# First attention: maxima scores from 64 rows of the array, two heads at once, with three banks for maxima and three for transposed scores

### What is the reference?

```python
q = q.reshape(b, t, 2 * HEADS, half).transpose(0, 2, 1, 3)
k = k.reshape(b, n, 2 * HEADS, half).transpose(0, 2, 1, 3)
v = v.reshape(b, n, HEADS, dh).transpose(0, 2, 1, 3)
lam = jnp.exp(jnp.sum(lambda_q1 * lambda_k1)) - jnp.exp(jnp.sum(lambda_q2 * lambda_k2)) + LAMBDA_INIT
scale = 1.0 / jnp.sqrt(jnp.float32(half))
att = jax.nn.softmax(jnp.einsum('bhtd,bhnd->bhtn', q, k) * scale, axis=-1)
att = att.reshape(b, HEADS, 2, t, n)
att = att[:, :, 0] - lam * att[:, :, 1]
out = jnp.einsum('bhtn,bhnd->bhtd', att, v)
...
x = x + jnp.tanh(g_xattn[0]) * out
```

### What does the change do?

`score_a` multiplies 64 rows instead of 128: head 0 or 1 of a group in the lower half of the partitions and head 2 or 3 in the upper one, two heads in turn, for each of two query tiles. There are three single banks for maxima, handed over one at a time, and three single banks for transposed scores, in place of two pairs; ScalarE's exp is issued for each head alone. To leave two banks for the products, two groups share a bank half: the weights of `times_v` are 18 columns wide (zeros and v, or v and zeros, read from a wider `vp`, and no longer from a copy in `vbuf`), and the results are saved, turned and combined twice a batch instead of four times.

```diff
-        BANK_A, BANK_B, BANK_O = (0, 1), (2, 4), (6, 7)
+        BANK_A, BANK_B, BANK_O = (0, 1, 2), (3, 4, 5), (6, 7)
+VPAIR = 2 * VCOLS
+HEAD_ORDER = (0, 2, 1, 3)
-SAVE_LAG, TURN_LAG, COMBINE_LAG = 7, 9, 9
+SAVE_LAG, TURN_LAG, COMBINE_LAG = 11, 13, 13
-        LATE_BANKS = (2, 3, 4, 5, 7)
+        LATE_BANKS = (3, 4, 5, 7)
...
+            v_wide = vp[:, 0:TILES * HEADS_A * VPAIR].rearrange("p (a c) -> p a c", c=VPAIR)
+            nc.gpsimd.memset(v_wide[:, :, 0:VCOLS], 0.0)
+            nc.gpsimd.memset(v_wide[:, :, VPAIR - 1:VPAIR], 1.0).then_inc(v_ones, 1)
...
-            def score_a(b, s, a):
+            def score_a(b, s, pair):
+                g = 2 * pair // ROWT
+                unit = b * A_TILES + 2 * pair
+                if unit + 1 >= len(BANK_A):
+                    pe.wait_ge(a_used, unit + 2 - len(BANK_A))
                 for t in range(TPB):
-                    mm = nc.tensor.matmul(ps[:, BANK_A[a % 2], SEQ * t:SEQ * t + SEQ],
-                                          qaug[s][:, g, P * t:P * t + P], kaug[s][:, g, r, :],
-                                          start=True, stop=True)
-                mm.then_inc(a_full, 1)
+                    for i in range(2):
+                        r = HEAD_ORDER[(2 * pair + i) % ROWT]
+                        rows = slice(P // 2 * (r // 2), P // 2 * (r // 2 + 1))
+                        mm = nc.tensor.matmul(ps[:, max_bank(unit + i), SEQ * t:SEQ * t + SEQ],
+                                              qaug[s][rows, g, P * t:P * t + P], kaug[s][rows, g, r, :],
+                                              start=True, stop=True)
+                mm.then_inc(a_full, 2)
...
             def score_b(b, s, turn, k):
-                    pe.wait_ge(exp_done, b * B_TILES + (k - 1))
+                head = 2 * (b * B_TILES + k)
+                if head + 1 >= len(BANK_B):
+                    pe.wait_ge(exp_done, head + 2 - len(BANK_B))
...
             def times_v(b, h, last):
-                                          vbuf[s][:, nt, (GROUPS * r + g) // 2, :], pexp[(2 * g + r // 2) % PRING][:, r % 2, nt, :],
-                                          start=nt == 0, stop=nt == TPB - 1)
+                    head = (b * TPB + nt) * HEADS_A + (GROUPS * r + g) // 2
+                    first = head * VPAIR + (0 if u else VCOLS)
+                    mm = nc.tensor.matmul(ps[P // ROWT * r:P // ROWT * r + VPAIR, BANK_O[half], at:at + SEQ],
+                                          vp[:, first:first + VPAIR], pexp[(2 * g + r // 2) % PRING][:, r % 2, nt, :],
+                                          start=u == 0 and nt == 0, stop=u == 1 and nt == TPB - 1)
...
                 for k in range(B_TILES):
-                        score_a(b + 1, (s + 1) % SLOTS, 2 * k)
+                        score_a(b + 1, (s + 1) % SLOTS, k)
-                    late = (k - TURN_LAG) % B_TILES
-                    if late % 4 == 0:
-                        if k >= TURN_LAG:
-                            turn_o(b, late // 4)
-                        elif not first:
-                            turn_o(b - 1, late // 4)
-                    if not last:
-                        score_a(b + 1, (s + 1) % SLOTS, 2 * k + 1)
+                    if k == TURN_LAG:
+                        turn_o(b, 0)
+                    if k == TURN_LAG - B_TILES // 2 and not first:
+                        turn_o(b - 1, 1)
...
-                    nc.scalar.activation(pexp[k % PRING][:], ps[:, bank:bank + 2, :].rearrange("p r (n t) -> p r n t", n=TPB),
-                                         ACT.Exp, scale=SCALE_A).then_inc(exp_done, 1)
+                    for r in range(2):
+                        nc.scalar.activation(pexp[k % PRING][:, r], ps[:, head_bank(2 * (b * B_TILES + k) + r), :].rearrange("p (n t) -> p n t", n=TPB),
+                                             ACT.Exp, scale=SCALE_A).then_inc(exp_done, 1)
...
-            def combine(b, q):
+            def combine(b, half):
+                c.link(nc.vector.reciprocal(r[:], turned[:, :, HEADW_A:VPAIR:VCOLS]))
+                c.link(nc.vector.tensor_tensor(r[:], r[:], coef[:].unsqueeze(1).broadcast_to([P, 2 * TPB * ROWT, 2]), ALU.mult))
+                nc.vector.tensor_tensor(ov[:, rows], turned[:, :, 0:VPAIR].rearrange("p n (u c) -> p n u c", u=2)[:, :, :, 0:HEADW_A],
+                                        r[:].unsqueeze(3).broadcast_to([P, 2 * TPB * ROWT, 2, HEADW_A]), ALU.mult).then_inc(o_scaled, 1)
```

More of the change, by code:

```diff
@@ L209, in build @@
         attn0, ffn0 = ExitStack(), ExitStack()
-        vp = sb("vp", [P, TILES, HEADS_A, VCOLS], F32, attn0)
+        vp = sb("vp", [P, TILES * HEADS_A * VPAIR + VCOLS], F32, attn0)
         qaug = [sb(f"qaug{i}", [P, GROUPS, SEQ], BF16, attn0) for i in range(SLOTS)]
         kaug = [sb(f"kaug{i}", [P, GROUPS, ROWT, SEQ], BF16, attn0) for i in range(SLOTS)]
-        vbuf = [sb(f"vbuf{i}", [P, TPB, HEADS_A, VCOLS], F32, attn0) for i in range(SLOTS)]
         nmax = [sb(f"nmax{i}", [P, TPB, ROWT, HALF], F32, attn0) for i in range(2)]
@@ L221, in build @@
         oT0 = [sb(f"oT0_{i}", [P, 2 * TPB, P], F32, attn0) for i in range(2)]
-        ov = sb("ov", [P, QUADS, 2, TPB * ROWT * HEADW_A], F32, attn0)
+        ov = sb("ov", [P, QUADS * TPB * ROWT, 2, HEADW_A], F32, attn0)
         od = sb("od", [P, QUADS, TPB, ROWT, HEADW_A], F32, attn0)
-        rs = [sb(f"rs{i}", [P, 2 * TPB, ROWT], F32, attn0) for i in range(2)]
+        rs = [sb(f"rs{i}", [P, 2 * TPB * ROWT, 2], F32, attn0) for i in range(2)]
         early, loop_a = ExitStack(), ExitStack()
@@ L316, in build @@
         aug_loaded = [sem(f"aug_loaded{i}") for i in range(SLOTS)]
-        v_loaded = [sem(f"v_loaded{i}") for i in range(SLOTS)]
         m_loaded = [[sem(f"m_loaded{i}_{h}") for h in range(2)] for i in range(SLOTS)]
@@ L397, in store_m, with bank_m @@
                                 mT[half][ROWT * HALF * m:ROWT * HALF * (m + 1), :]).then_inc(m_loaded[s][half], 16)
+        def bank_m(b, half):
+            bank = BANK_O[0] if b == 0 else BANK_O[1 - half]
+            return ps[0:ROWT * MROWS * HALF, bank, 0:SEQ // 2].bitcast(BF16)
         def clip_hi_of(m):
@@ L417, in by_head, with max_bank, head_bank @@
             return bank.rearrange("p (h d) -> p h d", d=HEADW_B)
-        def head_bank(k):
-            return BANK_B[k % 2]
+        def max_bank(unit):
+            return BANK_A[unit % len(BANK_A)]
+        def head_bank(head):
+            return BANK_B[head % len(BANK_B)]
         @block.sync
@@ L450, in load_batch @@
                 load_zeros(s)
-                load_v(b, s)
             def store_side(b, side):
@@ L708, in rows_of @@
                 return slice(P // ROWT * r, P // ROWT * r + KROWS + MROWS)
-            def score_a(b, s, a):
-                g, r = a // ROWT, a % ROWT
-                if not (isinstance(b, int) and b * A_TILES + a < 2):
-                    pe.wait_ge(a_used, b * A_TILES + (a - 1))
-                for t in range(TPB):
-                    mm = nc.tensor.matmul(ps[:, BANK_A[a % 2], SEQ * t:SEQ * t + SEQ],
-                                          qaug[s][:, g, P * t:P * t + P], kaug[s][:, g, r, :],
-                                          start=True, stop=True)
-                mm.then_inc(a_full, 1)
+            def score_a(b, s, pair):
[3 more added lines that the diff above has]
+                    pe.wait_ge(a_used, unit + 2 - len(BANK_A))
+                for t in range(TPB):
+                    for i in range(2):
[5 more added lines that the diff above has]
+                mm.then_inc(a_full, 2)
             def turn_max(b, half):
+                if b > 1 or (b == 1 and half):
+                    pe.wait_ge(o_scaled, 2 * b - 2 + half)
                 pe.wait_ge(m_split, b * 2 + half + 1)
-                if not (isinstance(b, int) and b * 2 + half < 1):
+                if b * 2 + half >= 1:
                     pe.wait_ge(m_copied, b * 2 + half)
-                if not (isinstance(b, int) and b == 0):
-                    pe.wait_ge(o_scaled, b * QUADS - (1 if half else QUADS - 1))
                 for t in range(TPB):
-                    mm = nc.tensor.transpose(
-                        ps[0:ROWT * MROWS * HALF, BANK_M, 0:SEQ // 2].bitcast(BF16)[:, P * t:P * t + P],
-                        mpart[half][:, t, :, :, :], identb[:])
+                    mm = nc.tensor.transpose(bank_m(b, half)[:, P * t:P * t + P], mpart[half][:, t, :, :, :], identb[:])
                 mm.then_inc(m_turned, 1)
@@ L740, in score_b @@
                     pe.wait_ge(m_loaded[s][1], (turn + 1) * (16 * MROWS))
-                if not (isinstance(b, int) and b * B_TILES + k < 2):
-                    pe.wait_ge(exp_done, b * B_TILES + (k - 1))
+                head = 2 * (b * B_TILES + k)
+                if head + 1 >= len(BANK_B):
+                    pe.wait_ge(exp_done, head + 2 - len(BANK_B))
                 for t in range(TPB):
@@ L745, in score_b @@
                         h4 = 2 * (k % 2) + r
```

(110 more changed lines are left out.)

15 lines of the change are left out of this document (3 added, 12 removed).

### What does the profiler show before the change?

One profiled execution on the slowest core, in us unless ns is written; L12 is line 12 of the kernel. 1 busy time (PEld: TensorE's weight loads), 2 busy tenths in 40 slices (PEclk: granted clock), 3 DMA queues, 4 the chain that ended last, 5 costly groups with the idle time before them and its releaser, 6 DMA issues.

```text
span 627.0 us, 15820 instructions
## 1 busy us (share of the span) xinstructions
PE 549.9 (88%) x6594; PEld 356.5 (57%) x6594; DVE 451.3 (72%) x1054; ACT 345.4 (55%) x511; POOL 204.7 (33%) x169
## 2 busy tenths in 40 slices
PE   3686999999999999554987789999999999998684
PEld 2442343443434343253987367878878877787581
DVE  6586799999999996539677487676666667666534
ACT  3245677777777779530340576575565757574230
POOL 4098001101001011148000066464645656465050
PEclk9687799999999999855899699999999999999857
DMA  7222223253232000250000100000000000000002
GB/s 199 76 65 72 83 61 108 66 185 92 65 88 73 4 3 2 91 178 1 1 1 2 35 18 19 2 20 2 19 3 20 2 2 3 2 3 2 1 1 67
DMA packets 39807, 27.19 MB, mean 43 GB/s; under 512 B 6089, under 2 KB 36665, under 8 KB 39609
## 3 DMA queue, kind: packets, MB, share of 16 engines
q1 hardware_dynamic: 37824, 25.31, 14.1%
q10 hardware_dynamic: 1912, 0.89, 0.5%
HBM read 15.20 MB, written 7.34 MB: 36 GB/s over the span
## 4 chain that ended last, share of the span: by engine, by line
PE 69%; DVE 19%; ACT 5%; issue 4%; POOL 1%; ACTq 1%; DMA 0%; DVEq 0%; POOLq 0%
PE ps L716 10%; PE ps L766 8%; PE ps L945 6%; PE ps L925 6%; DVE nmax L1347 5%; PE ps L746 5%; PE ps L985 5%; PE ps L931 3%; PE ps L963 2%; DVE onehot L1468 2%; PE ps L964 2%; PE ps L904 2%; PE ps L965 2%; PE ps L976 2%; PE ps L966 2%
## 5 line engine op out<-in xcount | busy, mean ns | idle before, releaser
L1347 DVE TENSOR_REDUCE nmax<-ps 128x2 f32<-128x512 f32 x256 | 166.1, 687 | 21.6 <-PE ps L716 16.1
L652 POOL TENSOR_TENSOR pclo<-pclip 128x1024 f16<-128x1024 f32 x64 | 123.8, 1934 | 116.1 <-DVE pclip L1563 116.1
L1141 ACT ACTIVATE pexp<-ps 128x1024 f32<-128x1024 f32 x128 | 130.0, 1027 | 46.4 <-PE ps L746 43.2
L716 PE MATMUL ps<-kaug,qaug 128*128 128x256 bf16 x512 | 92.8, 287 | 13.0 <-DVE nmax L1347 7.1
L1563 DVE TENSOR_SCALAR pclip<-pclip 128x1024 f32<-128x1024 f32 x64 | 47.7, 746 | 46.4 <-ACT pclip L1246 46.0
L766 PE MATMUL ps<-pexp,vbuf 128*9 128x256 f32 x1024 | 79.8, 385 | 0.8 <-ACT mT L1085 0.5
L1246 ACT ACTIVATE pclip<-ps 128x1024 f32<-128x1024 f32 x64 | 65.6, 1025 | 15.8 <-PE ps L945 12.8
L963 PE MATMUL ps<-v,pclip 128*128 128x65 f16 x512 | 67.2, 193 | 3.1 <-DVE on L1535 3.1
L716 PEld LDWEIGHTS ps<-kaug,qaug 128*128 128x128 bf16 x512 | 37.0, 99 | 56.7 <-DVE nmax L1347 34.9
L964 PE MATMUL ps<-v,pclip 128*128 128x64 f16 x512 | 67.3, 195 | 0.0
L966 PE MATMUL ps<-v,pclo 128*128 128x65 f16 x512 | 67.1, 193 | 0.0
(11 more groups left out here) (235 smaller groups left out, 1012.8 us busy)
## 6 DMA issues: line engine op xcount, KB each, us to landing
qk_dram<-parts SPq DMA_DIRECT2D x90, 64.0 KB, 2.1
qaug<-qk_dram SPq DMA_DIRECT2D x32, 96.0 KB
kaug<-qk_dram SPq DMA_DIRECT2D x30, 96.0 KB
w<-in_L_ffn_w SPq DMA_DIRECT2D x1, 2048.0 KB, 8.3
vbuf<-vp SPq DMA_DIRECT2D x8, 144.0 KB, 2.3
wkv<-in_L_xattn_Wkv SPq DMA_DIRECT2D x1, 1024.0 KB, 5.9
out<-x SPq DMA_DIRECT2D x4, 256.0 KB, 2.3
cx<-in_ctx SPq DMA_DIRECT2D x1, 896.0 KB, 7.5
```

Source lines behind the costliest of these rows:

```text
L652: nc.gpsimd.tensor_tensor(pclo[m % RING_B][:], pclip[m % RING_B][:], clip_hi_of(m), ALU.subtract).then_inc(s_low, 1)
L716: mm = nc.tensor.matmul(ps[:, BANK_A[a % 2], SEQ * t:SEQ * t + SEQ], qaug[s][:, g, P * t:P * t + P], kaug[s][:, g, r, :], start=True, stop ...
L1141: nc.scalar.activation(pexp[k % PRING][:], ps[:, bank:bank + 2, :].rearrange("p r (n t) -> p r n t", n=TPB), ACT.Exp, scale=SCALE_A).then_ ...
L1347: nc.vector.tensor_reduce(nmax[g // HALF][:, :, r, g % HALF], ps[:, BANK_A[a % 2], :].rearrange("p (t n) -> p t n", t=TPB), AX.X, ALU.max, ...
```

### How fast was the old version?

| what | value |
|---|---|
| median of 3 runs (lowest to highest) | 627.86 us (624.91 to 629.02) |
| the profiled execution's own time; its span | 628.97 us; 627.0 us |
| mean granted clock of TensorE, share of full speed | 0.912 |
| busy over the span | PE 549.9 us (88%), DVE 451.3 (72%), ACT 345.4 (55%), POOL 204.7 (33%) |
| first attention: projections; loop over 8 batches | about 0 to 60 us; about 60 to 259 us |
| L716, scores for maxima, x512 | 92.8 us busy, 287 ns each |
| L746, transposed scores, x512 | 51.1 us busy, 278 ns each |
| L766, products with v, x1024 | 79.8 us busy, 385 ns each |
| one `combine` near 165 us: L1369, L1371, L1372 | 0.25, 0.17 and 0.29 us |
| a piece of the chain in a steady step: L746 x4, L716 x4, L766 x8 | 0.32, 0.54 and 0.55 us |

### What was predicted before the run?

VectorE was to bind after TensorE, at 24.0 us a batch with hand-over; 9.8 us saved in seven batches, 1.5 lost in the last, about 2 gained in the opening: 627.9 - 10.3 = 617.6; predicted 617.5 us, 8 in 10 between 607 and 628.

### Faster or slower?

New time over old: 0.9726, so faster.

| | before | after |
|---|---|---|
| median | 627.41 us (624.91 to 629.02, 4 runs) | 610.0 us (608.44 to 611.55, 4 runs) |
| ratio | 1 | 0.9726, 95% interval 0.9678 to 0.9774 |
| span of the profiled execution | 627.0 us | 609.5 us |
| one batch of the first loop | 25.37 us | 22.44 us |

The kernel is 2.7% faster. The lines of the page of after that answer to those of before: L1350 is the reduce to the maxima, L1146 the exp, L775 the products with v, L722 the scores for the maxima, L752 the transposed scores (columns: busy us and mean ns of one, then idle time before them and what ended it).

What follows compares the result with a forecast made beforehand.

Steps and rivals of the forecast that it cites:

- TensorE binds, VectorE stands close behind: First attention's loop before the change: TensorE sets the pace, busy 29.86 of 30 us; VectorE 27.79 of 30.
- 4.4 us a batch off TensorE, which leaves 21: First loop: cheaper matmuls for maxima (16 x 0.22) and two fewer output turns (2 x 0.44) leave TensorE some 21 us.
- VectorE then binds, with 22.4 us of work a batch: First loop after the change: fewer but larger combines save VectorE about 1.1 us, leaving 22.4 us a batch; it binds.
- I expect 24.0 us a batch, not 22.4: First loop: TensorE's fixed order and banks coming free within one 0.6 us instruction make a batch 24.0 us.
- ScalarE gets dearer: 16 x 0.16 = 2.6 us a batch: First loop: one 1027 ns exp becomes two near 0.59 us; less two saves, ScalarE goes from 19.4 to 20.8 us.
- The strongest rival: First loop: ScalarE's exps and copies delay transposed scores, TensorE waits and starves VectorE; 26.2 us a batch, 635 us; slower 0.11.
- The last batch loses about 1.5: Last batch of the first loop, without maxima: it hangs on exp and loses about 1.5 us.
- The opening gives back about 2: Opening maxima at the low clock, four matmuls at 0.85 to 1.14 us on the chain: about 2 us saved.
- seven at 1.4 = 9.8: First loop: seven batches with maxima, each 1.4 us shorter, save 9.8 us.

### Why was the prediction right, and where it missed?

**The main cause.** The kernel went from 627.41 to 610.0 us because the matmuls for the maxima of two heads run at once in the two halves of the array. That frees TensorE, which set the pace of the first attention's loop, and VectorE sets it now. With 128 rows put back and all else kept as changed, the kernel took 626.86 us (ratio to before 0.9982, 0.9961 to 1.0004), and a batch 24.73 us against 22.44 for the full change and 25.37 before. So the pairing gives 2.29 us of the 2.93 a batch, the banks and the halved number of combines 0.64, counted in this order. The two belong together: banks and combines alone left the time of the whole kernel as it was, and the pairing with only two banks for maxima made the kernel slower (658.19 us). With 64 rows, but both heads in the same half, the four matmuls took 0.54 us at the full clock, no less than with 128 rows: it is the concurrency, not the number of rows. The Trainium skill, "TensorEngine Tiling (Array Packing)", Overview, gives up to 2x for a contraction of at most 64 rows; here the trace agrees: the four matmuls went from 0.54 to about 0.33 us on the chain, 1.6x at the full clock, and from 0.97 to 0.54, 1.8x, at the low one.

**"TensorE binds, VectorE stands close behind."** Right. TensorE was busy for 29.86 of 30 us; after, for 28.23, and VectorE for 29.48 instead of 27.79.

**"4.4 us a batch off TensorE, which leaves 21."** Right: 28.23 of 30 us, in a batch of 22.44, are 21.1. The piece of 0.54 us became 0.33 to 0.34, and two turns of 0.44 us a batch went; each that is left stands at 0.59 in the closing stretch, as in the kernel before.

**"VectorE then binds, with 22.4 us of work a batch."** Right, and shown: a batch took 22.44 us, of which the profile has VectorE busy for 22.05, and splitting each combine in two, which added 0.90 us of VectorE work a batch, made a batch longer by 0.89.

**"I expect 24.0 us a batch, not 22.4."** This step failed, and it is the main reason why 617.5 us was 7.5 too high. The prediction took 1.6 us a batch for the hand-over between engines, argued from banks that come free only 0.6 us ahead. VectorE hardly waits at all. In the stretch from 60 to 220 us after, the trace has 2.6 us of waiting for TensorE, in four places, and all four lie before 80 us (VectorE's waits: us in total, times, longest):

```profile
DVE nmax L1350 <- PE ps L722: 2.6, 4, 0.8
```

With three banks TensorE has one reduce's 0.6 us to deliver two more heads, and needs 0.39 even when it starts from a wait. With only two banks the fear came true: the same paired matmuls in the kernel before took 29.02 us a batch and 658.19 us in all, with VectorE idle for 0.48 to 0.56 us in each step that its chain shows. The concern was sound for the design with two banks and was carried over to one where a row of the trace (0.32 us for the four transposed matmuls) already said that it fits.

**"ScalarE gets dearer: 16 x 0.16 = 2.6 us a batch."** Mis-sized. The price of one isolated 128x512 activation (0.59 us) was doubled; back to back, two exps take 1.09 us (four take 2.19), only 0.06 to 0.07 more than the single one of 1.03, so some 1.1 us a batch (timeline of ScalarE after):

```profile
131.84 1.09 ACT L1146 ACTIVATE pexp<-ps 128x512 f32<-128x512 f32 x2 [0.46 <-PE ps L752]
```

ScalarE stands at 25.23 of 30 us. The strongest rival was that ScalarE holds up TensorE, and TensorE then VectorE, for 635 us. Its first half is there: from 100 to 200 us the weight loads of the transposed scores waited for an exp for 24.1 us, where they had waited for 10.3 before. Its second half isn't: none of this reached VectorE, which had no wait for TensorE in that time.

**"The last batch loses about 1.5."** The number came out for the stretch between GpSimd's last two additions, 13.64 to 15.11 us, but the cause only in part: the exp for each head alone, put into the kernel before, lengthened that stretch by 0.64 us. Some 0.26 more lies behind the last exp, where the save, the turn and one larger combine follow each other (3.45 to 3.71 us up to the addition). The remaining 0.6 comes with the banks or the later saves and not with the pairing, since it stayed with 128 rows put back (15.10 us); which of them wasn't isolated. This stretch is only 11 of the last batch's 16 steps. In the stretch before it 11 steps with maxima should save 2.0 us at 2.93 a batch, and it became 1.5 shorter, so an estimated 0.5 more was lost in the five steps without maxima: about 2.0 us for the whole batch.

**"The opening gives back about 2."** This term did not come out. GpSimd's first addition came 2.5 us earlier, but a whole batch of the loop and a part of the next lie before it. The opening itself can be read where TensorE begins the ninth step of the first batch (timeline of PE, before and after):

```profile
72.62 0.39 PE L746 MATMUL ps<-qaug,kaug 26*128 26x256 bf16 x4
```

```profile
72.48 0.39 PE L752 MATMUL ps<-qaug,kaug 26*128 26x256 bf16 x4
```

Up to there the change had gained 0.14 us, not 2. From there to the first addition lie 13 steps, which at 2.93 us a batch save 2.4, and that is the 2.5. The four matmuls at the low clock did fall from 0.97 to 0.54 us, but the changed kernel began its loop 0.9 us later (first transposed scores at 55.81 instead of 54.90 us), and its clock rose later: the granted clock was 0.71 from 68 to 70 us before, and 0.72 only from 70 to 72 us after. The opening also moves from kernel to kernel (the first addition came at 95.72 us in one and at 99.43 in another that differ there only in the order of the heads), so one trace of each doesn't fix this term to better than some us.

The sum in the prediction's own terms, with the measured numbers: 6.5 batches at 2.93 = 19.0 us (the prediction had seven at 1.4 = 9.8), 0.1 for the opening and the first eight steps (2), minus about 2.0 for the last batch (minus 1.5), and 0.3 in the rest of the program: 17.5 us of the profiled span, where the prediction had 10.3. Two misses partly cancel: the loop gave far more than forecast and the opening almost nothing.

### What carries over to other kernels?

When small matmuls leave half of the array's rows empty, put two independent ones in the two halves and interleave them; zero rows or fewer rows in one half bring nothing. Give the pair a third buffer, so that the consumer has one to work on while two are filled: without it the same matmuls made this kernel 4.8% slower instead of 2.7% faster. For the new bound, take the sum of the next engine's busy time where the producer's piece fits into one of the consumer's, as here (0.39 us from a wait, against 0.6), and price back-to-back instructions by rows that show them back to back. When a term is read from marks in a trace, count how many steps of the loop lie before the mark.

### What did the runs show of the hardware?

The order of the heads alone decided TensorE's clock. With 64 rows, but both heads of a pair in the same half of the array, the granted clock stayed at 0.50 (1.2 GHz) from about 60 to 380 us, though TensorE was busy for 80.00 of 80 us in two stretches of it; all four timed runs lay between 759 and 764 us. With 128 rows for the first four batches and then the very same matmuls, the clock was 1.00 (2.4 GHz) from 76 us on and stayed there through the loop (one run). In the changed kernel, and with 128 rows throughout, the clock rose at about 70 us. So the same loop ran in a slow and in a fast way, 42.3 and 24.7 us a batch, depending on what was done before. The Trainium skill, "TensorE: Matmul & The Clock Gate", What's actually happening, says that a clock gate is set by how busy the engine has been and that activity releases it. Here the trace agrees with that only in part: an engine that the profile shows as busy without a gap was not released for some 290 us (72 to 360 us). In the code, the openings of the changed kernel's variants that ended in a release and the one that didn't differ only in the rows and halves of the matmuls for the maxima; in the traces TensorE had also stood idle more before its loop got going (busy 5.59 of 10 us from 60 to 70 us, against 9.33 in the changed kernel and 9.50 with 128 rows). Which of the two decides, and why, no run here shows.

Two 128x512 exps in a row cost 1.09 us, against 1.03 for one 128x1024 exp: splitting an activation over two PSUM banks is nearly free when the two follow each other.
